# Sum over source nodes in the last layer of a four-layer graph network: fp32 operands in place of three bf16 terms

## The diff under test

The fp32 row sums go into `sum_pair` as they are, with source one-hots written in fp32. The splitting (`high`, `middle`, `remainder`, `low`) is gone. The fp32 one-hots of a block are written in two halves, `node_hots(2b)` and `node_hots(2b+1)`, into two buffers of six buckets each; a block's sum is 64 columns in PSUM and copied out, where it was 192 columns and reduced over the terms.

```diff
@@ -382,13 +382,13 @@
         dst_hot = [ap.bitcast(BF16) for ap in (aggT[:, O3:O3 + NCH * P // 2], work[:, 0:NCH * P // 2])]
         src_slot = dst_slot.rearrange("p (k b o) -> p k b o", k=GROUPS, o=1)
         w_slot = dst_f[:, 0:CELL_COLS]
-        node_hot = [ap[:, 0:GROUPS * P_NODE // 2].bitcast(BF16) for ap in (dst_rel, w_edge)]
+        node_hot = [ap[:, 0:HALF * P_NODE] for ap in (dst_rel, w_edge)]
         weighted = [in_agg(3, s)[:, D:D + 2 * TERMS * D] for s in range(SLOTS)]
         row_sum = [stats_win[:, k * 2 * D:(k + 1) * 2 * D] for k in range(RING)]
         block_sum = [gath_all[0:P_NODE, k * CF:(k + 1) * CF] for k in range(2)]
         assert O3 + NCH * P // 2 <= N + WINDOW and GROUPS * P_NODE // 2 <= CELL_TILES and BLOCKS % CB == 0
         ps_rows = [ps[3 + s] for s in range(SLOTS)]
-        ps_block = [ps[6 + k][0:P_NODE, 0:TERMS * D] for k in range(2)]
+        ps_block = [ps[6 + k][0:P_NODE, 0:D] for k in range(2)]
 
 
         s_x = sem("x_loaded")
@@ -1254,15 +1254,6 @@
                                              scale=w_slot[:, c:c + 1])
                     ins.then_inc(s_cgc, 1)
 
-                def high(q):
-                    act.wait_ge(s_rsum, q + 1)
-                    wait_for(act, s_cs, pairs_done + q - RING + 1)
-                    act.activation(cell_term(q, 0), by_cell(row_sum[q % RING]), ACT.Copy).then_inc(s_hi, 1)
-
-                def middle(q):
-                    act.wait_ge(s_r1, terms_done + q + 1)
-                    act.activation(cell_term(q, 1), by_cell(row_sum[q % RING]), ACT.Copy).then_inc(s_mid, 1)
-
                 def turn(i):
                     if i >= 0:
                         copy_totals(Item(0, i, SLOTS, SLOTS), ps[2][:, 0:TILES * D])
@@ -1274,12 +1265,8 @@
 
                 turn(-1)
                 for t in range(-2, LAYER_PAIRS):
-                    if t >= 0:
-                        middle(t)
                     if t + 2 < LAYER_PAIRS:
                         weigh(t + 2)
-                    if 0 <= t + 1 < LAYER_PAIRS:
-                        high(t + 1)
                     if t in TAIL3_AT:
                         turn(TAIL3_AT.index(t))
 
@@ -1994,34 +1981,26 @@
                     if of[-1] == NCH - 1:
                         ins.then_inc(s_dhot, 1)
 
-                def node_hots(b):
-                    wait_for(dve, s_cs, pairs_done + (b - 1) * HALF if b > 1 else 0)
-                    V.tensor_tensor(node_hot[b % 2].rearrange("p (k n) -> p k n", n=P_NODE),
-                                    iota_w[:, 0:P_NODE].rearrange("p (o n) -> p o n", o=1).to_broadcast([P, GROUPS, P_NODE]),
-                                    src_slot[:, :, b, :].to_broadcast([P, GROUPS, P_NODE]), ALU.is_equal).then_inc(s_shot, 1)
+                def node_hots(h):
+                    b, half = divmod(h, 2)
+                    wait_for(dve, s_cs, pairs_done + (h - 1) * HALF // 2 if h > 1 else 0)
+                    V.tensor_tensor(node_hot[half].rearrange("p (k n) -> p k n", n=P_NODE),
+                                    iota_w[:, 0:P_NODE].rearrange("p (o n) -> p o n", o=1).to_broadcast([P, HALF, P_NODE]),
+                                    src_slot[:, half * HALF:(half + 1) * HALF, b, :].to_broadcast([P, HALF, P_NODE]),
+                                    ALU.is_equal).then_inc(s_shot, 1)
 
                 def sum_terms(q):
                     dve.wait_ge(s_cgc, pairs_done + q + 1)
-                    wait_for(dve, s_lo, terms_done + q - RING + 1 if q >= RING else 0)
+                    wait_for(dve, s_cs, pairs_done + q - RING + 1 if q >= RING else 0)
                     V.tensor_reduce(by_cell(row_sum[q % RING]), weighted[q % SLOTS].rearrange("p (e t d) -> p e d t", e=2, t=TERMS),
                                     AX.X, ALU.add).then_inc(s_rsum, 1)
-
-                def remainder(q):
-                    dve.wait_ge(s_hi, terms_done + q + 1)
-                    to = by_cell(row_sum[q % RING])
-                    V.tensor_tensor(to, to, cell_term(q, 0), ALU.subtract).then_inc(s_r1, 1)
-
-                def low(q):
-                    dve.wait_ge(s_mid, terms_done + q + 1)
-                    V.tensor_tensor(cell_term(q, 2), by_cell(row_sum[q % RING]), cell_term(q, 1), ALU.subtract).then_inc(s_lo, 1)
 
                 def keep_block(b):
                     dve.wait_ge(s_cs, pairs_done + (b + 1) * HALF)
                     if b % CB == 0:
                         c = b // CB
                         dve.wait_ge(s_hkd[c % 2], 16 * (table_uses(c % 2, 1) + c // 2))
-                    V.tensor_reduce(block_sum[b // CB % 2][:, b % CB * D:(b % CB + 1) * D],
-                                    ps_block[b % 2].rearrange("p (t d) -> p d t", t=TERMS), AX.X, ALU.add).then_inc(s_wadd, 1)
+                    V.tensor_copy(block_sum[b // CB % 2][:, b % CB * D:(b % CB + 1) * D], ps_block[b % 2]).then_inc(s_wadd, 1)
 
                 def turn(i):
                     if i + 2 < TAILS:
@@ -2042,7 +2021,8 @@
                     if t + 1 < LAYER_PAIRS:
                         sum_terms(t + 1)
                     if t >= 0:
-                        low(t)
+                        if i == 2:
+                            node_hots(2 * b + 1)
                         if b + 1 < BLOCKS:
                             if i == 0:
                                 dst_hots(b + 1, 0)
@@ -2050,14 +2030,12 @@
                             if i == 1:
                                 dst_hots(b + 1, 2)
                                 dst_hots(b + 1, 3)
-                            if i == 3:
-                                node_hots(b + 1)
+                            if i == 5:
+                                node_hots(2 * b + 2)
                         if i == 2 and b > 0:
                             keep_block(b - 1)
                     if t in TAIL3_AT:
                         turn(TAIL3_AT.index(t))
-                    if t + 1 < LAYER_PAIRS:
-                        remainder(t + 1)
                 keep_block(BLOCKS - 1)
 
             dve.wait_ge(s_lists3, 1)
@@ -2500,14 +2478,15 @@
 
                 def sum_pair(q):
                     b, i = divmod(q, HALF)
-                    pe.wait_ge(s_lo, terms_done + q + 1)
+                    pe.wait_ge(s_rsum, q + 1)
+                    if i % (HALF // 2) == 0:
+                        pe.wait_ge(s_shot, 2 * BATCHES + 2 * b + 2 * i // HALF + 1)
                     if i == 0:
-                        pe.wait_ge(s_shot, 2 * BATCHES + b + 1)
                         wait_for(pe, s_wadd, 2 * SUMS + b - 1)
                     for e in range(2):
                         k = 2 * i + e
-                        ins = T.matmul(ps_block[b % 2], node_hot[b % 2][:, k * P_NODE:(k + 1) * P_NODE],
-                                       cell_h[q % RING][:, e * TERMS * D:(e + 1) * TERMS * D],
+                        ins = T.matmul(ps_block[b % 2], node_hot[k // HALF][:, k % HALF * P_NODE:(k % HALF + 1) * P_NODE],
+                                       row_sum[q % RING][:, e * D:(e + 1) * D],
                                        start=(k == 0), stop=(k == GROUPS - 1))
                     ins.then_inc(s_cs, 1)
```

## The program it belongs to

```
def _L3_gnn_ref(node_repr, edges, edge_weights, ...):       # edges = stack([src, dst])
    dst, src = (edges[0], edges[1])
    nbr = node_repr[src]
    msgs = _bn_relu(nbr @ W_prep + b_prep, ...)
    msgs = msgs * edge_weights[:, None]
    agg = jax.ops.segment_sum(msgs, dst, num_segments=num_nodes)
    cnt = jax.ops.segment_sum(jnp.ones_like(edge_weights), dst, num_segments=num_nodes)
    agg = agg / jnp.maximum(cnt, 1.0)[:, None]
    h = jnp.concatenate([node_repr, agg], axis=1)
    return _bn_relu(h @ W_upd + b_upd, ...)
```

## The kernel as it stood

| what | value |
|---|---|
| median of three executions | 7,550.92 us |
| the profiled execution: time, span of the trace | 7,549.61 us, 7,547.7 us |
| first and last `sum_pair` matmul (L2509) | 5,532.4 us, 7,385.3 us |
| busy in the 400 us from 6,300 us: TensorE, its weight loads, VectorE, ScalarE, GpSimd | 264.53, 251.01, 309.50, 181.25, 284.51 us |
| granted TensorE clock there, as a share of full speed | 0.77 |
| L2509, bf16 matmul of 192 columns, mean | about 0.300 us |
| L1999, source one-hots of a block, 1,500 columns, mean | 1.71 us |

### Its profile

The page is one execution under the profiler, slowest core; times in us unless marked ns, Lnnn a source line. Parts: engine busy times, 40 slices in busy tenths (PEclk is TensorE's granted clock), DMA queues, the critical chain, the costliest instruction groups (busy, mean ns, idle before and its releaser), DMA issues.

```text
span 7547.7 us, 117063 instructions
## 1 busy us (share of the span) xinstructions
PE 5467.8 (72%) x29156; PEld 3743.5 (50%) x29174; DVE 4731.5 (63%) x14738; ACT 3077.3 (41%) x10168; POOL 4743.3 (63%) x3991
## 2 busy tenths in 40 slices
PE   3788888888887784777787567778856666666664
PEld 3444444444455653544432454444746666666663
DVE  7666666666666655444456544555557777777774
ACT  1333333333344435655554322222334444444442
POOL 3666666666677735777770577776046667767771
PEclk9877777777788866778896578898567777777775
DMA  1311111111112202222220322222123333333333
GB/s 45 115 40 39 40 40 40 40 39 40 40 45 48 47 20 63 63 63 61 59 56 25 80 65 64 63 61 49 29 42 41 40 38 44 42 41 42 43 42 105
DMA packets 415473, 376.94 MB, mean 50 GB/s; under 512 B 216187, under 2 KB 319879, under 8 KB 414701
## 3 DMA queue, kind: packets, MB, share of 16 engines
q0 software_dynamic: 215616, 129.75, 15.1%
q1 hardware_dynamic: 195408, 240.44, 9.9%
q10 hardware_dynamic: 3926, 0.89, 0.1%
HBM read 307.43 MB, written 63.33 MB: 49 GB/s over the span
## 4 chain that ended last, share of the span: by engine, by line
PE 40%; DVE 20%; DMA 15%; issue 11%; POOL 6%; ACT 5%; DVEq 1%; SPq 1%; POOLq 0%; ACTq 0%
DMA gath<-table,idx 13%; PE ps L2232 9%; PE ps L2196 8%; POOL gath L857 6%; PE ps L2471 5%; DVE aggT L1945 3%; DVE onehot L1935 3%; PE ps L2167 2%; PE ps L2182 2%; DVE stats_win L2006 2%; ACT aggT L1253 2%; PE ps L2270 2%; PE ps L2285 2%; PE ps L2288 1%; DVE cells_h L2016 1%
## 5 line engine op out<-in xcount | busy, mean ns | idle before, releaser
L857 POOL DMA_INDIRECT gath<-table,idx x3156 | 3362.1, 1065 | 1478.3 <-issue 1097.7
L917 POOL DMA_INDIRECT acc<-aggT,to_idx x796 | 1287.0, 1617 | 848.2 <-ACT aggT L1218 634.4
L2196 PE MATMUL ps<-onehot,gath 128*64 128x128 f32 x3184 | 546.5, 328 | 510.6 <-DMA gath<-table,idx 510.1
L2471 PE MATMUL ps<-aggT,onehot 128*128 128x128 f32 x1592 | 358.9, 397 | 577.8 <-DVE aggT L1945 577.8
L1740 DVE TENSOR_SCALAR work<-iota_w,hT 128x32 bf16<-128x32 f16 (+11 forms) x2400 | 578.4, 301 | 303.6 <-PE ps L2288 300.7
L2196 PEld LDWEIGHTS ps<-onehot,gath 128*64 128x64 f32 x3184 | 439.7, 166 | 570.4 <-DMA gath<-table,idx 567.5
L1075 ACT ACTIVATE hT<-ps 128x256 f32<-128x256 f32 x391 | 150.2, 384 | 1351.1 <-PE ps L2172 1351.1
L1153 ACT ACTIVATE cells_h<-ps 128x384 bf16<-128x384 f32 x1200 | 560.6, 481 | 286.7 <-PE ps L2270 284.6
L1728 DVE TENSOR_SCALAR hT<-hT,part_no 125x1280 bf16<-125x1280 f16 x240 | 136.9, 570 | 776.9 <-PE ps L2270 599.6
L2196 PE MATMUL ps<-onehot,hT 128*64 128x128 f32 x3128 | 512.3, 317 | 139.2 <-DVE hT L1633 104.5
L2471 PEld LDWEIGHTS ps<-aggT,onehot 128*128 128x128 f32 x1592 | 309.4, 289 | 600.4 <-issue 598.7
(11 more groups left out here) (326 smaller groups left out, 12166.3 us busy)
## 6 DMA issues: line engine op xcount, KB each, us to landing
hT<-cell_rows SPq DMA_DIRECT2D x240, 312.5 KB
gath<-table,idx POOLq DMA_INDIRECT x3156, 2.5
hT<-in_edge_attr SPq DMA_DIRECT2D x390, 128.0 KB
aggT<-cell_dst SPq DMA_DIRECT2D x100, 384.0 KB
acc<-zeros SPq DMA_DIRECT2D x104, 125.0 KB
acc<-aggT,to_idx POOLq DMA_INDIRECT x796, 3.2
table<-work SPq DMA_DIRECT2D x100, 125.0 KB
aggT<-acc SPq DMA_DIRECT2D x100, 125.0 KB
```

Of the source, the lines that this page charges most:

```text
L857: nc.gpsimd.indirect_dma_start(out=gath[g.slot][:, j * D:(j + 1) * D], out_offset=None, in_=table[L][:, :], in_offset=bass.IndirectOffsetO ...
L917: nc.gpsimd.indirect_dma_start(out=acc[j][:, :], out_offset=bass.IndirectOffsetOnAxis(ap=to_idx[g.slot][:, j:j + 1], axis=0), in_=total[g. ...
L2196: ins = T.matmul(to, rows[:, j * D:(j + 1) * D], onehot[slot][:, j * WINDOW:(j + 1) * WINDOW], start=(j == 0), stop=(j == TILES - 1))
L2471: ins = T.matmul(to[:, tile], onehot[n.slot][:, tile], same[n.slot][:, tile], start=True, stop=True)
```

## On the chip

Faster: a run takes 4.7% less time than it did.

The kernel after the change takes 7,195.27 us (median of four, 7,188.78 to 7,206.56 us), the one before, beside it, 7,554.18 us. The ratio is 0.953, with a 95% interval of 0.951 to 0.9549: about 359 us less, where 7,330 us was predicted with a range down to 7,255 us. The profiled execution took 7,189.94 us (span 7,188.1 us).

A forecast was written before the change was run, and what follows sets the result against it. A ring of waits was taken as the bound; 1.2 us for subtractions and 0.3 to 0.5 us for alternation, less 0.3 us, was put at 1.1 us, 199 times: some 220 us, giving 7,330 us (7,255 to 7,430 us, 8 in 10).

The forecast's parts named there:

- a ring of waits: Fourth layer's cell totals: VectorE, TensorE and ScalarE wait on each other in turn, no engine full, about 9.3 us a turn.
- VectorE's subtractions: Fourth layer's stage: two subtractions a pair leave VectorE, about 0.2 us each back to back, some 1.2 us a turn.
- the alternation with ScalarE: Lost ping-pong: middle term ahead of the weighing and wait for the high term, 0.3 to 0.5 us a turn.
- TensorE's part: TensorE's product in each turn, read as 2.05 us; the forecast sum gave it no gain.
- its clock is a risk only: Lower granted clock with four-pass matmuls stretches TensorE's part by over 1 us a turn; chance of slower 0.03.
- wait for the weighing: VectorE gets ahead and waits for weighing of the pair gathered behind the turn's transposes, giving back perhaps 0.3 us.
- floor of 7.7 us a turn: GpSimd's four scatters a turn, 4 x 1.631 us plus about 0.3 us issue each, 7.7 us under the turn.
- ring of 8.2 us: Expected turn of the fourth layer's stage after the change, about 8.2 us, 1.1 us less, 199 times.
- the fp32 operands themselves cost nothing to speak of: One-hots and sum matmuls in the fourth layer's stage: nothing charged for fp32, the sum matmuls being off the path.
- A neighbour's 0.284 us: Time of a matmul of the fp32 sum's form, 64 columns, taken as no more than the bf16 ones of 192.
- the feared doubling: VectorE's fp32 one-hot writes take twice as long, 1.7 us more a block or 170 us; chance of slower 0.03.
- the next row starts 2.9 us after the product began: Profile reading of a turn before the change: VectorE's next row begins 2.9 us after TensorE's product starts.

## Looking back

### Why the prediction was right in direction and wrong in size

The main cause of the outcome: in the fourth layer's stage, VectorE and ScalarE split each pair's fp32 row into three bf16 terms by turns, and in each of the 199 turns VectorE stood waiting for a term behind ScalarE's copy of TensorE's product. That splitting is gone, and a turn, the stage's length over 199, takes 7.48 us instead of 9.31 us. Going back step by step from the kernel after: the two subtractions a pair on VectorE alone add 77 us (7,271.9 us), the two copies on ScalarE another 60 us (7,331.8 us), letting the four wait for each other another 143 us (7,475.2 us); the 66 to 70 us that are left to the kernel before come with TensorE's side or the one-hots in halves, and 33 us were had in the kernel before by nothing but a second copy of each sum matmul, which raised TensorE's granted clock. So 280 of some 350 us are the splitting, half of that its mutual waits. The steps were taken in this one order only.

Point by point:

- That a ring of waits held the stage (VectorE waits for ScalarE, ScalarE for TensorE, TensorE for VectorE), and not a full engine: right. With a quarter of the scatters left out the kernel before took 7,535.9 us, 0.9987 of its time.
- That VectorE's subtractions are on the path, some 1.2 us a turn: right in kind, too large in size. Put back alone they cost 0.46 us a turn (7.94 against 7.48 us). VectorE's busy time did rise by 1.17 us a turn, near the 1.2 us of the sum, but they fill time in which VectorE otherwise waits: its waits fell from 1.53 us a turn without them to 0.72 us with them. Against the ring without the fourth scatter, 7.29 us, they cost at most 0.65 us.
- That the alternation with ScalarE would give 0.3 to 0.5 us a turn: this is one of the two terms that failed. The waits alone were worth 0.76 us a turn (8.94 against 8.18 us), ScalarE's two copies a pair another 0.24 us (8.18 against 7.94 us), which the sum did not have at all: they delay the weighing that VectorE waits for next.
- That TensorE's part stays as it was and its clock is a risk only: this is the other term that failed; it was put at nothing and had a price, with the opposite sign of the risk. In 1,100 us of the stage the turn's product kept TensorE busy 210.5 us for 117 turns before, 1.80 us a turn (the 2.05 us that the prediction read was one of the longer ones), and 200.1 us for 146 turns after, 1.37 us a turn, 0.43 us less. The mean granted clock went from 0.76 to 0.89 of full speed, that is, it stood longer at 2.4 GHz and less long at 1.2 GHz. With the splitting kept beside the new sum it was 0.84 already and the turn 0.37 us shorter than before, 0.25 us of it the product's. Without the splitting TensorE also stands idle less, 262 us of 1,100 us against 334 us. That the clock is a cause and not only a companion is shown by the kernel before with each sum matmul done twice: clock 0.84, product 1.57 us, 33 us faster for doing more. The Trainium skill ("TensorE: Matmul & The Clock Gate", Part 1, "What's actually happening") says that the clock gate follows how busy TensorE has been recently. The runs agree in the direction: with 5,686 matmuls in 1,100 us in the place of 4,838 the clock was 0.84 and not 0.76. The busy time of the whole stretch doesn't give the clock by itself: it was 0.84 with 734.90 us busy there and 0.84 with 819.97 us in the kernel with the four operations without waits.

```profile
L2449 PE MATMUL ps<-aggT,onehot 128*128 128x128 f32 x1172 | 200.1, 324 | 258.2 <-DVE aggT L1932 247.8 <-issue 10.3
```

  That is the product's group after (its mean 0.324 us); before it was 0.396 us.
- That VectorE would come to wait for the weighing, 0.3 us a turn: it does, 94.2 us in 146 turns, 0.64 us, and for scatters to land another 0.82 us. Both are waits of an engine that is no longer the bound.
- That GpSimd's scatters set a floor of 7.7 us a turn, under a ring of 8.2 us: the floor is real and measured 7.48 us. A scatter took 1.580 us on average in the 1,100 us, where it had taken 1.623 us there before (1.631 us in the longer stretch that was read); the median is 1.542 us in both, and why fewer are long after the change is not shown. The ring fell below it, to 7.29 us, so the kernel ended on this floor, 43 us above the ring.
- That the fp32 operands themselves cost nothing to speak of: right for the path, wrong for TensorE. A neighbour's 0.284 us was read as the time of one fp32 matmul, but the trace has two such instructions for each, so the sums take 1.90 us of TensorE a turn where the bf16 ones took 1.27 us. VectorE waited for them 9.3 us in 1,100 us. The fp32 one-hots take 1.86 us a block and not the 3.4 us of the feared doubling, against 1.71 us for bf16.

The prediction took 1.1 us from a turn; 1.83 us went. Its own terms, 1.2 us for the subtractions and 0.3 to 0.5 us for the alternation, less 0.3 us for the new wait, add up to 1.2 to 1.4 us and not to 1.1 us (7,272 to 7,312 us), which is still too little. And of its reading that the next row starts 2.9 us after the product began: what starts then is a subtraction; the next row reduction starts 3.9 us after it, which changes no term of the sum:

```profile
6504.97 0.59 DVE L2006 TENSOR_REDUCE stats_win<-aggT 128x128 f32<-128x384 f32 x1
```

That the direction came out right rests on the ring, which was read rightly. That the subtractions were priced too high, 1.2 us against 0.46 us, hid a part of what was left out; that is luck. The steps do not stand quite alone: as the ring got shorter, the product got shorter too, from 1.55 us a turn with the splitting kept to 1.48 us without its waits and to 1.37 us without the splitting. So at most 0.07 us of the 0.76 us for the waits, and 0.18 us of the 1.46 us for the whole splitting, is TensorE's product.

### What to carry to other kernels

When two engines alternate on small pieces behind a third, price the alternation by the idle time it ends, less the idle time that comes in its place, and add it to the durations of the instructions: here the waits (143 us) were worth as much as the four instructions a pair that stood in them (137 us). Where TensorE is partly idle and its granted clock is below full, ask whether the change gives it more to do or shorter gaps, since its share of the ring can then get shorter, and put that term into the sum with its own sign. Count the instructions in the trace against the matmuls in the program before you take the mean of one as the price of a matmul. And look for the next bound at once: an engine whose busy time a turn plus its issue gaps comes near the new turn, here GpSimd at 7.5 us, is where the gain ends.

### What the runs showed of the hardware

- Added TensorE work made a kernel faster: 1,200 redundant matmuls raised the granted clock from 0.76 to 0.84 in the stage and took 33 us (0.49%, interval 0.33 to 0.66%) off the time.
- An indirect accumulating scatter of 128 rows of 256 bytes held GpSimd 1.54 us (median) with about 0.28 us before the next; back to back there was one per 1.88 us on average (584 in 1,100 us), and they landed 3.2 us after issue (median).
- An fp32 matmul of 64 columns against 125 columns of weights stood in the trace as two instructions of 0.28 to 0.29 us each, a bf16 one of 192 columns as one of 0.30 us (at a mean clock of 0.76; 0.27 to 0.28 us at 0.84). The sum of a turn kept TensorE busy 1.90 us in fp32 and 1.27 us in bf16.
- Writing one-hots in fp32 cost VectorE 9% more than in bf16 (2 x 0.931 us against 1.713 us); how much of that is the second instruction was not separated.
